# Five batch parts (256, 512, 512, 512, 256 columns) in place of four of 512 in a recommendation tower

### Which function is being tuned?

```python
e = jnp.stack([tbl_0[ids[:, 0]], ..., tbl_31[ids[:, 31]]], axis=1)      # (2048, 32, 64), f32
p, q = e[:, rows, :], e[:, cols, :]                                      # the 496 pairs
pij = jnp.einsum('bpe,dpe,bpd->bp', p, kernel, q)
z = pij @ W.T + b                                                        # 256 wide
h = jnp.concatenate([z, dense_ctx], axis=1)
h = jnp.maximum(h @ W_top1 + b_top1, 0.0)                                # 512 wide
h = jnp.maximum(h @ W_top2 + b_top2, 0.0)                                # 256 wide
y = h @ W_top3
```

### Which lines change?

The parts get widths of 256, 512, 512, 512 and 256 columns. The buffers keep their size, and every instruction works on the first `WIDTHS[part]` columns. The order of the steps within a part stays as it was, so there are five rounds of it; a block of a narrow part takes 4 gathers and 2 transposes, where a wide one takes 8 and 4.

```diff
-PARTS = BATCH // PB
+WIDTHS = (256, 512, 512, 512, 256)
+PARTS = len(WIDTHS)
+STARTS = [sum(WIDTHS[:part]) for part in range(PARTS)]
...
+        def gathered_so_far(part, c):
+
+            return sum(2 * WIDTHS[x // BLOCKS] // P for x in range(c % NE, BLOCKS * part + c + 1, NE))
...
-                    for bt in range(BT):
-                        col = (part * BT + bt) * FIELDS + f
+                    for bt in range(WIDTHS[part] // P):
+                        col = (STARTS[part] // P + bt) * FIELDS + f
...
-                nc.scalar.copy(emb_t[:, c, :], side_ps[:]).then_inc(emb_ready, 1)
+                width = WIDTHS[part]
+                nc.scalar.copy(emb_t[:, c, 0:width], side_ps[:, 0:width]).then_inc(emb_ready, 1)
...
-                    nc.vector.tensor_tensor(prod[:, at % NP], t_ps[:, at % NTB], p, ALU.mult).then_inc(prod_ready, 1)
+                    nc.vector.tensor_tensor(prod[:, at % NP, :, 0:width], t_ps[:, at % NTB, :, 0:width], p, ALU.mult
+                                            ).then_inc(prod_ready, 1)
...
-                    done = nc.tensor.matmul(t_ps[:, at % NTB, n, :], k_sb[rows, u, :], emb_t[rows, c, :], start=True, stop=True)
+                    done = nc.tensor.matmul(t_ps[:, at % NTB, n, 0:WIDTHS[part]], k_sb[rows, u, :], emb_t[rows, c, 0:WIDTHS[part]],
+                                            start=True, stop=True)
```

More of the change, by code:

```diff
@@ L119, in sem @@
             return ctx.enter_context(nc.semaphore(name))
-        ids_sb = sb("ids_sb", [P, PARTS * BT * FIELDS], I32)
+        ids_sb = sb("ids_sb", [P, BATCH // P * FIELDS], I32)
         ident = sb("ident", [P, P])
@@ L149, in mlp_bank @@
             if in_side(what, part):
-                return side_ps[:]
+                return side_ps[:, 0:WIDTHS[part]]
             at = n if what == LAYER1 else M1 + n
-            return t_ps[:, at // 2, at % 2, :]
+            return t_ps[:, at // 2, at % 2, 0:WIDTHS[part]]
         ids_in = sem("ids_in")
@@ L254, in copy_pij @@
                     wait(act, h1_ps, M1 * part)
-                nc.scalar.copy(pij[:, kt, :], acc_ps[:]).then_inc(pij_ready, 1)
+                width = WIDTHS[part]
+                nc.scalar.copy(pij[:, kt, 0:width], acc_ps[:, 0:width]).then_inc(pij_ready, 1)
                 act.wait_ge(pij_ready, KT * part + kt + 1)
@@ L258, in copy_pij @@
                     if at_kt == kt:
-                        act.dma_start(pij[row:row + 1, kt, :], dense_t[n:n + 1, part * PB:(part + 1) * PB]
+                        act.dma_start(pij[row:row + 1, kt, 0:width], dense_t[n:n + 1, STARTS[part]:STARTS[part] + width]
                                       ).then_inc(dense_in[kt], 16)
@@ L264, in relu1 @@
                 act.wait_ge(b_folded, M1)
-                nc.scalar.activation(h1_sb[:, m, :], mlp_bank(part, LAYER1, m), ACT.Relu,
+                nc.scalar.activation(h1_sb[:, m, 0:WIDTHS[part]], mlp_bank(part, LAYER1, m), ACT.Relu,
                                      bias=b1_fold[:, m:m + 1]).then_inc(h1_ready, 1)
@@ L270, in relu2 @@
                 act.wait_ge(h2_ps, M2 * part + m + 1)
-                nc.scalar.activation(h2_sb[:, m, :], mlp_bank(part, LAYER2, m), ACT.Relu,
+                nc.scalar.activation(h2_sb[:, m, 0:WIDTHS[part]], mlp_bank(part, LAYER2, m), ACT.Relu,
                                      bias=b2_sb[:, m:m + 1]).then_inc(h2_ready, 1)
@@ L277, in copy_y @@
                 wait(act, out_done, 16 * part)
-                nc.scalar.copy(y_sb[:], side_ps[:, 0:PB // COLS]).then_inc(y_ready, 1)
+                width = WIDTHS[part]
+                nc.scalar.copy(y_sb[:, 0:width // COLS], side_ps[:, 0:width // COLS]).then_inc(y_ready, 1)
                 act.wait_ge(y_ready, part + 1)
-                act.dma_start(out[:, part * PB:(part + 1) * PB].rearrange("o (c n) -> (o c) n", c=COLS),
-                              y_sb[0:P:P // COLS, :]).then_inc(out_done, 16)
+                act.dma_start(out[:, STARTS[part]:STARTS[part] + width].rearrange("o (c n) -> (o c) n", c=COLS),
+                              y_sb[0:P:P // COLS, 0:width // COLS]).then_inc(out_done, 16)
             run = {TRANSPOSE: copy_block, FOLD: copy_fold, LAYER1: relu1, LAYER2: relu2, LAYER3: copy_y, SUMS: copy_pij}
@@ L303, in _ @@
                         wait(dve, summed, (at - NP) // SUM_UNITS + 1)
-                    p = emb_t[:, m:m + 1, :].broadcast_to([P, 2, PB]) if m == m2 else emb_t[:, m:m + 2, :]
-                    nc.vector.tensor_tensor(prod[:, at % NP], t_ps[:, at % NTB], p, ALU.mult).then_inc(prod_ready, 1)
+                    width = WIDTHS[part]
+                    p = emb_t[:, m:m + 1, 0:width].broadcast_to([P, 2, width]) if m == m2 else emb_t[:, m:m + 2, 0:width]
+                    nc.vector.tensor_tensor(prod[:, at % NP, :, 0:width], t_ps[:, at % NTB, :, 0:width], p, ALU.mult
+                                            ).then_inc(prod_ready, 1)
         @block.tensor
@@ L329, in transpose_block @@
             def transpose_block(part, c):
-                use = (BLOCKS * part + c) // NE
-                pe.wait_ge(gather_in[c % NE], (use + 1) * 2 * BT * 16)
-                for bt in range(BT):
+                pe.wait_ge(gather_in[c % NE], 16 * gathered_so_far(part, c))
+                for bt in range(WIDTHS[part] // P):
                     done = nc.tensor.transpose(side_ps[:, bt * P:(bt + 1) * P], gathered[:, c % NE, bt, :], ident[:])
@@ L369, in sum_products @@
                 pe.wait_ge(prod_ready, NU * part + SUM_UNITS * (s + 1))
+                width = WIDTHS[part]
                 for t in range(2 * SUM_UNITS * s, 2 * SUM_UNITS * (s + 1)):
                     col, slot = t % COLS, t // COLS % SLOTS
-                    done = nc.tensor.matmul(acc_ps[32 * col:32 * col + 32, :], selector[:, 30 - 2 * slot:62 - 2 * slot],
-                                            prod[:, (NU * part + t // 2) % NP, t % 2, :], start=slot == 0, stop=slot == SLOTS - 1)
+                    done = nc.tensor.matmul(acc_ps[32 * col:32 * col + 32, 0:width], selector[:, 30 - 2 * slot:62 - 2 * slot],
+                                            prod[:, (NU * part + t // 2) % NP, t % 2, 0:width], start=slot == 0, stop=slot == SLOTS - 1)
                 done.then_inc(summed, 1)
@@ L381, in layer1 @@
                         pe.wait_ge(dense_in[kt], 16 * rows * (part + 1))
-                    done = nc.tensor.matmul(mlp_bank(part, LAYER1, m), w_fold[:, kt, m * P:(m + 1) * P], pij[:, kt, :],
+                    done = nc.tensor.matmul(mlp_bank(part, LAYER1, m), w_fold[:, kt, m * P:(m + 1) * P], pij[:, kt, 0:WIDTHS[part]],
                                             start=kt == 0, stop=kt == KT - 1)
@@ L388, in layer2 @@
                 for k in range(M1):
-                    done = nc.tensor.matmul(mlp_bank(part, LAYER2, m), w2_sb[:, k, m * P:(m + 1) * P], h1_sb[:, k, :],
+                    done = nc.tensor.matmul(mlp_bank(part, LAYER2, m), w2_sb[:, k, m * P:(m + 1) * P], h1_sb[:, k, 0:WIDTHS[part]],
                                             start=k == 0, stop=k == M1 - 1)
@@ L395, in layer3 @@
                 pe.wait_ge(w3_ready, 1)
+                own = WIDTHS[part] // COLS
                 for k in range(M2):
                     for col in range(COLS):
-                        done = nc.tensor.matmul(side_ps[P // COLS * col:P // COLS * (col + 1), 0:PB // COLS], w3_sb[:, k, :],
-                                                h2_sb[:, k, PB // COLS * col:PB // COLS * (col + 1)],
+                        done = nc.tensor.matmul(side_ps[P // COLS * col:P // COLS * (col + 1), 0:own], w3_sb[:, k, :],
+                                                h2_sb[:, k, own * col:own * (col + 1)],
                                                 start=k == 0, stop=k == M2 - 1)
```

### What does the profiler show before the change?

How to read it: one execution, slowest core, us unless ns; L and a number is a source line. 1 busy time by engine, 2 the same in 40 slices (tenths; PEclk the granted TensorE clock), 3 DMA queues, 4 the chain that set the end, 5 groups by cost and what they waited for, 6 DMA issues and landing times.

```text
span 909.1 us, 10942 instructions
## 1 busy us (share of the span) xinstructions
PE 861.9 (95%) x4648; PEld 314.1 (35%) x4648; DVE 592.9 (65%) x516; ACT 68.8 (8%) x118; POOL 484.0 (53%) x518
## 2 busy tenths in 40 slices
PE   0869999999999999999999999999999999999998
PEld 0324333333333333333333333333333333333333
DVE  0135787888765468788766548888875558888860
ACT  0110000000110010000010010000010110000001
POOL 6777777777777777453377775433377730000000
PEclk9997999999999999999999999999999999999999
DMA  9411111111111111000011110000011100000000
GB/s 323 175 27 28 27 27 27 27 27 28 27 27 27 28 28 27 16 20 12 13 27 27 27 27 21 18 13 13 13 26 27 28 15 1 1 1 1 1 1 1
DMA packets 22704, 27.94 MB, mean 31 GB/s; under 512 B 11280, under 2 KB 11808, under 8 KB 22656
## 3 DMA queue, kind: packets, MB, share of 16 engines
q0 software_dynamic: 16384, 16.81, 8.2%
q1 hardware_dynamic: 4368, 8.65, 2.7%
q10 hardware_dynamic: 1904, 1.78, 0.6%
HBM read 27.20 MB, written 0.01 MB: 30 GB/s over the span
## 4 chain that ended last, share of the span: by engine, by line
PE 91%; POOL 5%; issue 2%; ACT 1%; DMA 1%; DVE 0%
PE t_ps L361 51%; PE acc_ps L372 26%; POOL gathered L203 5%; PE side_ps L382 5%; PE side_ps L333 4%; PE side_ps L389 2%; PE t_ps L382 2%; ACT emb_t L245 1%; PE t_ps L389 1%; DMA ids_sb<-ids 0%; PE side_ps L347 0%; DMA gathered<-tbl,ids_sb 0%; PE side_ps L398 0%; DVE prod L305 0%; ACT h_sb L266 0%
## 5 line engine op out<-in xcount | busy, mean ns | idle before, releaser
L305 DVE TENSOR_TENSOR prod<-t_ps,emb_t 128x1024 f32<-128x1024 f32 x512 | 592.6, 1218 | 287.6 <-PE t_ps L361 287.6
L203 POOL DMA_INDIRECT gathered<-tbl,ids_sb x512 | 483.3, 944 | 252.8 <-issue 152.4
L361 PE MATMUL t_ps<-emb_t,k_sb 64*128 64x512 f32 x2048 | 482.4, 608 | 0.0
L361 PEld LDWEIGHTS t_ps<-emb_t,k_sb 64*128 64x128 f32 x2048 | 186.7, 187 | 262.5 <-issue 151.7
L372 PE MATMUL acc_ps<-prod,selector 128*32 128x512 f32 x2048 | 246.3, 598 | 1.3 <-DVE prod L305 1.3
L372 PEld LDWEIGHTS acc_ps<-prod,selector 128*32 128x32 f32 x2048 | 53.4, 109 | 175.8 <-issue 89.5
L245 ACT COPY emb_t<-side_ps 128x512 f32<-128x512 f32 x64 | 37.4, 585 | 514.5 <-PE side_ps L333 512.5
L333 PE MATMUL side_ps<-ident,gathered 128*128 128x128 f32 x256 | 43.7, 295 | 30.5 <-DMA gathered<-tbl,ids_sb 25.8
L333 PEld LDWEIGHTS side_ps<-ident,gathered 128*128 128x128 f32 x256 | 28.0, 145 | 80.1 <-issue 72.4
L382 PE MATMUL side_ps<-pij,w_fold 128*128 128x512 f32 x96 | 44.4, 606 | 4.0 <-ACT emb_t L245 4.0
L382 PEld LDWEIGHTS side_ps<-pij,w_fold 128*128 128x128 f32 x96 | 17.3, 190 | 27.7 <-issue 22.2
(11 more groups left out here) (21 smaller groups left out, 22.4 us busy)
## 6 DMA issues: line engine op xcount, KB each, us to landing
k_sb<-kern SPq DMA_DIRECT2D x16, 512.0 KB, 15.3
gathered<-tbl,ids_sb POOLq DMA_INDIRECT x512, 2.4
pij<-dense_t ACTq DMA_DIRECT2D x64, 2.0 KB
h_sb<-w_ext ACTq DMA_DIRECT2D x2, 256.0 KB, 4.0
h_sb<-w ACTq DMA_DIRECT2D x2, 256.0 KB, 5.1
w_sb<-w ACTq DMA_DIRECT2D x1, 512.0 KB, 15.8
ids_sb<-ids SPq DMA_DIRECT2D x1, 256.0 KB, 4.2
y<-y_sb ACTq DMA_DIRECT2D x4, 2.0 KB
```

The costliest lines, as they stand in the source:

```text
L203: nc.gpsimd.indirect_dma_start(out=gathered[:, c % NE, bt, jj * EMB:(jj + 1) * EMB], out_offset=None, in_=tables[f], in_offset=bass.Indire ...
L305: nc.vector.tensor_tensor(prod[:, at % NP], t_ps[:, at % NTB], p, ALU.mult).then_inc(prod_ready, 1)
L361: done = nc.tensor.matmul(t_ps[:, at % NTB, n, :], k_sb[rows, u, :], emb_t[rows, c, :], start=True, stop=True)
```

### What were the times without the change?

| | |
|---|---|
| median of 3 runs | 910.96 us (910.89 to 911.35) |
| the profiled execution | 910.87 us, span 909.1 us |
| TensorE matmul busy | 861.9 us (95%) |
| VectorE busy | 592.9 us (65%) |
| GpSimd busy | 484.0 us (53%), 512 gathers of 944 ns |
| mean granted TensorE clock | 0.992 |
| chain that ended last | PE 91%; POOL 5%; issue 2%; ACT 1%; DMA 1% |
| TensorE waits for gathers | 25.8 us in 3 waits, the longest 19.8 |
| last products end, MLP of the last part starts | 883.34 us |

### Did it help?

The edit cost 1.8% of the run time.

The change made the kernel slower: 928.36 us (924.55 to 928.55, 4 runs) against 910.96 us; the ratio is 1.018 (95% interval 1.0154 to 1.0206, clear of 1).

What follows compares the result with a forecast made beforehand. The prediction took TensorE to bound the kernel, busy for 861.9 of 909.1 us. From 910.96 us it added 26 for narrow groups and 4 for the fifth round, took off 10 at the start and 2 at the end: 929 us, range 915 to 943.

Steps and rivals of the forecast that it cites:

- Half-width groups cost more than half: In the narrow parts, four units and their sums take 3.15 us in place of 2.745, over 2 x 32 groups: +26 us.
- The changes between products and sums: On TensorE, about 0.35 us a group goes to switching between products and sums, and stays at half width.
- The wait of the fourth unit for a PSUM buffer: In a narrow group, the fourth unit needs the first buffer back from VectorE: some 0.2 us more, with the load.
- Weight loads still hide: In the narrow parts, the 0.19 us weight load just fits into a pass of 0.21 us.
- The fifth round of transposes and MLP: One more round of transposes, layer changes and waits on the side bank adds an estimated 4 us.
- The hole at the start goes: From 60 to 80 us TensorE waits for gathers at clock 0.66; with 4 gathers a block about 10 us go.
- The first wait hardly shrinks: TensorE's very first wait stays nearly as long, as ScalarE's first block copy stands behind the weights until 22.79 us.
- The narrow end wins 2 us: The MLP behind the last products halves, its other half moves to the middle; shorter ReLUs and drains win about 2 us.

### Why the prediction came out right, and which of its terms were off

The main cause of the slowdown is that TensorE, busy for 95% of the time, pays costs for each half-width part that do not shrink with its columns. With the two narrow parts in the middle of the batch, where neither end gains by them, the kernel took 942.28 us, 31.3 more than the 911.01 of the kernel before. The narrow start paid some 14 us of that back and the narrow end nothing, which left 17.4.

- **Half-width groups cost more than half: right.** The prediction put a narrow group of four units and their sums at 3.15 us in place of 2.745, 26 us in all; the trace shows 3.13, so 24.6 us if all groups are alike. It named two parts, and each was shown by itself. The changes between products and sums do not shrink: with the sums after every two units at full width, one more pair of changes cost 0.33 us, which for 32 more pairs is about 11 us. The Trainium skill, TensorEngine Tiling (Array Packing), section Key Properties, says that changing the tiling mode drains TensorE; the trace agrees, with the 0.33 us between 64-row products and 32-column sums. No run separates such a drain from the first weight load behind a change, which starts only together with its passes (both at 106.01 us). The wait of the fourth unit for a PSUM buffer is the other: with VectorE's multiply cut to half of its columns in the narrow parts a group fell from 3.13 to 2.92 us and the kernel from 928.36 to 918.16.
- **Weight loads still hide: right.** Without that wait sixteen loads took 1.60 us for eight passes that stream about 1.71 (8 x 0.43 / 2).
- **The fifth round of transposes and MLP, which five parts need: too small.** Estimated at 4 us; the 31.3 us less the 24.6 of the groups leave 6.7. The split is rough: counted by the starts of TensorE's rows behind the first part it is 25.9 for products and sums and 5.4 for this round.
- **The hole at the start goes: right in kind, too small.** The prediction read 10 us from the stretch of 60 to 80 us alone. TensorE's wait for gathers (5.38 us, up to 66.5 us) and the half clock behind it (0.50 up to 72 us) did go, and no wait for gathers was left after the first. Measured as what is left over in the two spans, 926.6 - 909.1 = 17.5 = 31.3 + 0.3 - 14.1, the start won about 14 us. With both narrow parts first the kernel took 926.75 us, against 942.28 with the same parts in the middle, so 15.5 us, and 12 to 19 by its single runs. Part of what the stretch left out is the fold of the first layer, whose matmuls took 23.0 us before and 19.3 after; why they were shorter is not shown.
- **The first wait hardly shrinks: right.** The first block was there at 14.91 us in place of 19.85, but ScalarE's copy still stood behind the weights (24.59 us), and the first fold began at 25.11 us, 1.6 later than before.
- **The narrow end wins 2 us: wrong.** Behind the last products 25.62 us became 15.54, but the other half of that MLP goes to the middle, where TensorE is full; so far as predicted. The step that failed is the 2 us for shorter ReLUs and drains. TensorE's two waits behind the ReLUs at the end fell only from 1.60 to 1.17 us, and a new wait of 0.61 for the dense rows, whose DMA the shorter passes no longer cover, took that back. From the same early mark, the first copy of finished pair sums, to the end a kernel with a wide last part took 846.38 us and the changed one 846.68: 0.3 lost. The moved layers did not wait longer, as TensorE's waits on the PSUM bank that they share came to 12.5 us in both.

The total came within 0.7 us because these errors cancel: +1.3 for the narrow parts (31.3 in place of 26 + 4), -4.1 for the start and +2.3 for the end. That it came so close is luck.

### What carries over to other kernels?

Where one engine is busy nearly all the time, a smaller piece at either end of the batch only moves work: it can win what that engine idles there, and no more. Before halving a piece, look for what does not halve with it, the changes of tiling mode and the latency of the round trip through a neighbour that returns buffers; a ring of three buffers that was just deep enough at full width is too shallow at half. Six half-width buffers in the same six banks were not tried: if each product of a unit keeps a bank of its own, VectorE would read one half of a bank while TensorE writes the other. The Trainium skill, PSUM — Partial Sum Buffer, section "PSUM bank collisions raise a hardware error", says that two engines must not be in one bank and quadrant at once; no run here shows it.

### What did the runs show of the hardware that was not expected?

The kernels with a narrow start scatter: 924.55 to 928.55 us for the change, 923.65 to 930.19 with both narrow parts first, 914.84 to 919.24 with VectorE's multiply halved, while the kernel before (910.89 to 911.35) and the one with the narrow parts in the middle (942.23 to 942.43) agree within 0.5 us. In two profiles that run the same instructions in the first 75 us, the granted clock from 20 to 60 us was 0.81 and 0.85 in one, 0.91 and 0.91 in the other, and the first `pij` copy came at 79.92 against 75.52 us; what decides how early the clock comes up there stays open. The mean granted clock does not order the runs: with both narrow parts first the one of 923.65 us shows 0.996 and the one of 930.19 shows 0.998, and the kernel before stayed between 911.01 and 911.13 at 0.987 to 0.994. After the gather wait of the kernel before, from 66.5 to 72 us, the granted clock was 0.50, the 1.2 GHz level. And the clock column is no full account of it: from 23.5 to 47 us of the kernel before it reads 1.00, though a fold of six matmul records took 5.78 us there and 3.04 at 51 us.
